# Cross attention and experts: row maxima over two banks, a third bank of sums, fewer routing operations, final additions on POOL

**Profiler page.** The page is one execution under the profiler, slowest core; times in us unless marked ns, Lnnn a source line. Parts: engine busy times, 40 slices in busy tenths (PEclk is TensorE's granted clock), DMA queues, the critical chain, the costliest instruction groups (busy, mean ns, idle before and its releaser), DMA issues.

```text
span 270.3 us, 5756 instructions
## 1 busy us (share of the span) xinstructions
PE 250.0 (92%) x1661; PEld 194.1 (72%) x1661; DVE 199.9 (74%) x697; ACT 152.3 (56%) x356; POOL 157.0 (58%) x260
## 2 busy tenths in 40 slices
PE   7979899999999998999998679787999999999894
PEld 7856466576666666565655559677999999999884
DVE  2898768577777879889878766751677788777876
ACT  2636799787758777586767332321555545455340
POOL 3597854347971775888267770550366676666630
PEclk9999999999999999999999998999999999999999
DMA  6999991680009794010001110177559689594655
GB/s 185 384 356 395 396 409 63 65 90 2 0 0 143 253 393 154 21 55 8 1 9 52 51 39 10 32 245 208 160 146 297 206 262 306 155 287 162 172 178 197
DMA packets 28494, 44.24 MB, mean 164 GB/s; under 512 B 2752, under 2 KB 16064, under 8 KB 28464
## 3 DMA queue, kind: packets, MB, share of 16 engines
q1 hardware_dynamic: 21808, 36.57, 40.5%
q0 software_dynamic: 6656, 7.31, 12.6%
HBM read 27.05 MB, written 14.73 MB: 155 GB/s over the span
## 4 chain that ended last, share of the span: by engine, by line
PE 72%; DVE 15%; ACT 4%; issue 4%; POOL 2%; DMA 2%; DVEq 0%; ACTq 0%; POOLq 0%
PE ps L1719 8%; PE ps L1725 8%; PE ps L1736 8%; PE ps L1357 7%; PE ps L1383 6%; PE ps L1394 5%; PE ps L1398 4%; PE ps L1300 4%; PE ps L1634 4%; PE ps L1302 3%; PE ps L1301 3%; PE ps L1355 3%; PE ps L1381 2%; PE ps L1705 2%; DVE mpad L600 2%
## 5 line engine op out<-in xcount | busy, mean ns | idle before, releaser
L600 DVE TENSOR_REDUCE mpad<-ps 128x2 f32<-128x312 f32 x128 | 55.6, 475 | 18.4 <-PE ps L1357 18.2
L1058 POOL DMA_INDIRECT result_rows<-yo,dest x47 | 44.9, 955 | 34.3 <-DVE yo L833 33.7
L1125 ACT ACTIVATE pf<-ps 128x512 f32<-128x512 f32 x80 | 45.8, 594 | 17.1 <-PE ps L1383 9.8
L939 POOL DMA_INDIRECT slot_rows<-xr,slot x32 | 31.2, 975 | 20.3 <-DVE slot L500 11.2
L874 POOL TENSOR_SCALAR ks<-k_stack,cst 128x160 fp32r<-128x160 f32 x64 | 29.9, 479 | 21.5 <-DVE k_stack L572 21.4
L1357 PE MATMUL ps<-ks,qs 96*128 96x312 f32 x128 | 40.3, 380 | 1.1 <-DVE mpad L600 0.9
L1383 PE MATMUL ps<-qs,ks 128*128 128x512 f32 x64 | 31.7, 519 | 0.5 <-ACT pf L1125 0.5
L1285 ACT ACTIVATE e_s<-ps,wu 128x128 f32<-128x128 f32 x62 | 19.4, 363 | 21.8 <-PE ps L1719 21.8
L1357 PEld LDWEIGHTS ps<-ks,qs 96*128 96x128 f32 x128 | 24.1, 194 | 9.7 <-issue 5.4
L1736 PE MATMUL ps<-wd,e_h 128*128 (+1 forms) x188 | 28.6, 276 | 0.7 <-DVE yo L833 0.7
L1736 PEld LDWEIGHTS ps<-wd,e_h 128*128 128x128 f32 x188 | 24.7, 192 | 0.9 <-issue 0.9
(11 more groups left out here) (197 smaller groups left out, 581.2 us busy)
## 6 DMA issues: line engine op xcount, KB each, us to landing
wu<-w_biased SPq DMA_DIRECT2D x31, 322.0 KB, 3.7
wr<-w_up SPq DMA_DIRECT2D x1, 5152.0 KB, 25.4
w_biased<-wr SPq DMA_DIRECT2D x1, 5152.0 KB, 15.7
slot_rows<-zero SPq DMA_DIRECT2D x1, 3120.0 KB, 27.4
xg<-slot_rows SPq DMA_DIRECT2D x12, 260.0 KB
wd<-w_down SPq DMA_DIRECT2D x1, 2048.0 KB, 12.3
xo<-result_rows SPq DMA_DIRECT2D x3, 512.0 KB, 6.7
xs<-bor POOLq DMA_DIRECT2D x1, 1024.0 KB, 11.3
```

The source lines that it names most:

```text
L600: dve.tensor_reduce(mpad[:, m % 2, step // 2 * 2 + i, 2 * a:2 * a + 2], ps[:, KS_ + i, 0:2 * SKM].rearrange("p (c k) -> p c k", c=2), AX.X ...
L939: pool.indirect_dma_start(out=slot_dram[:, :], out_offset=bass.IndirectOffsetOnAxis(ap=slot[:, k, t:t + 1], axis=0), in_=xr[k][:, t, :], i ...
L1058: pool.indirect_dma_start(out=result_dram[:, :], out_offset=bass.IndirectOffsetOnAxis(ap=dest[:, n:n + 1], axis=0), in_=yo[:, n % RO, :], ...
L1125: act.activation(pf[:, n % RP, :], ps[:, ST_ + n % 2, :], ACT.Exp, scale=DK ** -0.5).then_inc(exp_done, 1)
```

**Timings so far.**

| what | value |
| --- | --- |
| time, median of 3 (lowest, highest) | 272.49 us (271.0, 272.62) |
| time of the profiled execution | 272.06 us |
| its span | 270.3 us |
| busy: TensorE, VectorE, POOL, ScalarE | 250.0, 199.9, 157.0, 152.3 us |
| granted TensorE clock, mean | 0.994 |

**Reference program.**

```python
def _L0_xattn_ref(Q, K, V, Wq, bq, Wk, bk, Wv, bv, Wo, bo, attn_mask):
    N_HEADS, D_K = 16, 8
    q, k, v = (project with bias, split in 16 heads of 8)
    scores = jnp.einsum('bhqd,bhkd->bhqk', q, k) / jnp.sqrt(jnp.float32(D_K))
    scores = jnp.where(attn_mask[None, None] == 0, -jnp.inf, scores)
    attn = jax.nn.softmax(scores, axis=-1)
    out = jnp.einsum('bhqk,bhkd->bhqd', attn, v).transpose(0, 2, 1, 3).reshape(Bq, Lq, D)
    return out @ Wo.T + bo

def _L0_ffn_ref(x, Wg, W1, b1, W11, b11, W2, b2, Ws1, bs1, Ws11, bs11, Ws2, bs2):
    E, H, K = 16, 256, 2                       # 16 experts, 2 per row; shared width 512
    logits = xf @ Wg
    _, topi = jax.lax.top_k(logits, K)
    gates = softmax over the two picked logits, 0 elsewhere
    for e in range(E):
        h = jax.nn.silu(xf @ W1[e] + b1[e]) * (xf @ W11[e] + b11[e])
        y = y + (h @ W2[e] + b2[e]) * gates[:, e, None]
    z = jax.nn.silu(xf @ Ws1 + bs1) * (xf @ Ws11 + bs11) @ Ws2 + bs2
    return y + z

# x (4, 512, 128), ctx_1024 (4, 154, 128), mask (512, 154)
x = x + _L0_xattn_ref(_layernorm(x), ctx_1024, ctx_1024, ..., mask)
x = x + _L0_ffn_ref(_layernorm(x), ...)
```

**Patch.**

`row_max` reduces both banks with one instruction in the second and fourth step of each group (in the first and third it stays at one instruction for each bank). The logits' two parts are added by one reduction; the slots use two buffers `base` and `thr` that already hold the block offset, and both choices are handled by one product and one reduction. The shared sums get a third bank (7), so that batch 2 no longer waits for the addition of batch 0, and the first turning of the routed rows (`turn_first`) waits for the addition of batch 0 alone; the first two products `down` wait for the other two. At the end POOL adds the results of pieces 0 and 2, VectorE those of pieces 1, 3 and 4, and the stores go in the order 1, 0, 2, 3, 4. Besides, the order within each engine's program is another in every batch (on TensorE, VectorE, ScalarE and POOL): for example the logits of the batch before come ahead of `scores(b, 3, 1)`, and the last turning of the outputs ahead of the shared products. The diff is cut to the parts named; of the new orders it has those of TensorE at the end of a batch and beside the shared expert.

```diff
-        AB_, SUM_ = 2, (0, 6)
+        AB_, SUM_ = 2, (0, 6, 7)
...
-            for i, (t, count) in enumerate(PIECES):
-                sp.wait_ge(out_done, i + 1)
+            for i, done, count in ((1, out_done, 1), (0, pool_added, 1), (2, pool_added, 2), (3, out_done, 2),
+                                   (4, out_done, 3)):
+                sp.wait_ge(done, count)
+                t, count = PIECES[i]
...
-                parts = ps[:, M_, 0:2 * QT * NE].rearrange("p (t a e) -> p t a e", a=2, e=NE)
-                link(dve.tensor_copy(lg[:, tiles, :], parts[:, :, 0, :]))
-                dve.tensor_tensor(lg[:, tiles, :], parts[:, :, 1, :], lg[:, tiles, :], ALU.add).then_inc(lg_done, 1)
+                parts = ps[:, M_, 0:2 * QT * NE].rearrange("p (t a e) -> p t e a", a=2, e=NE)
+                dve.tensor_reduce(lg[:, tiles, :], parts, AX.X, ALU.add).then_inc(lg_done, 1)
...
                     link(dve.tensor_tensor(q_jump[:, b, :], q_new[:, b, :], q_last[:, b, :], ALU.subtract))
-                    link(dve.tensor_tensor(piece[:, :, :], piece[:, :, :], per_row(q_jump[:, b, :]), ALU.mult))
-                    link(dve.tensor_tensor(piece[:, :, :], piece[:, :, :], per_row(q_last[:, b, :]), ALU.add))
-                    link(dve.scalar_tensor_tensor(out=rank[:, :, :], in0=piece[:, :, :], scalar=float(P),
-                                                  in1=rank[:, :, :], op0=ALU.mult, op1=ALU.add))
+                    link(dve.scalar_tensor_tensor(out=piece[:, :, :], in0=piece[:, :, :], scalar=float(P),
+                                                  in1=per_row(q_jump[:, b, :]), op0=ALU.mult, op1=ALU.mult))
+                    link(dve.tensor_tensor(rank[:, :, :], piece[:, :, :], rank[:, :, :], ALU.add))
                 else:
-                    for k, one in enumerate((one1, one2)):
-                        link(dve.tensor_tensor(scr2[:, tiles, :], one[:, tiles, :], rank[:, :, :], ALU.mult))
-                        link(dve.tensor_reduce(slot_f[:, k, tiles], scr2[:, tiles, :], AX.X, ALU.add))
+                    link(dve.tensor_tensor(scr2[:, :, :, :], one[:, :, tiles, :],
+                                           rank[:, :, :].unsqueeze(1).to_broadcast([P, 2, QT, NE]), ALU.mult))
+                    link(dve.tensor_reduce(slot_f[:, :, tiles], scr2[:, :, :, :], AX.X, ALU.add))
                     dve.tensor_copy(slot[:, :, tiles], slot_f[:, :, tiles]).then_inc(slots_done, 1)
...
-                dve.tensor_scalar(thr[:, b + 1, :], nb[:, b + 1, :], float(P), None, ALU.mult)
+                dve.tensor_scalar(kept[:, :], nb[:, b + 1, :], float(P), None, ALU.mult)
                 link(dve.scalar_tensor_tensor(out=q_step[:, :], in0=delta[:, b, :], scalar=0.0, in1=q_jump[:, b, :],
                                               op0=ALU.is_gt, op1=ALU.mult))
                 link(dve.tensor_tensor(q_last[:, b + 1, :], q_last[:, b, :], q_step[:, :], ALU.add))
+                for v, part in ((base, cum[:, b + 1, :]), (thr, kept[:, :])):
+                    last = dve.scalar_tensor_tensor(out=v[:, b + 1, :], in0=q_last[:, b + 1, :], scalar=float(P),
+                                                    in1=part, op0=ALU.mult, op1=ALU.add)
+                link(last)
...
             def row_max(b, m, step):
 
                 a = step % 2
+                if step in (1, 3):
+                    reach(dve, smax_mm, b, 32, 8 * m + 2 * step + 2)
+                    dve.tensor_reduce(mpad[:, m % 2, step // 2 * 2:step // 2 * 2 + 2, 2 * a:2 * a + 2],
+                                      ps[:, KS_:KS_ + 2, 0:2 * SKM].rearrange("p i (c k) -> p i c k", c=2),
+                                      AX.X, ALU.max, negate=True).then_inc(max_done, 2)
+                    return
...
-                dve.tensor_tensor(rows, ps[:, SUM_[c % 2], :].rearrange("p (q d) -> p q d", q=QT), rows,
+                dve.tensor_tensor(rows, ps[:, SUM_[c], :].rearrange("p (q d) -> p q d", q=QT), rows,
...
-            def add_results(i):
+            def add_results(i, k):
 
                 t, count = PIECES[i]
                 dve.wait_ge(ld_r[i], 16)
                 rows = xs[:, t:t + count, :]
-                link(dve.tensor_tensor(rows, rows, xo[:, t:t + count, 0, :], ALU.add))
-                return dve.tensor_tensor(rows, rows, xo[:, t:t + count, 1, :], ALU.add)
-
-            for c in range(B - 1):
-                linear_half(EARLY + c)
-                add_results(c).then_inc(out_done, 1)
-            linear_half(EARLY + B - 1)
+                return dve.tensor_tensor(rows, rows, xo[:, t:t + count, k, :], ALU.add)
+
+            linear_half(EARLY)
+            linear_half(EARLY + 1)
+            add_results(1, 0).then_inc(first_added, 1)
+            linear_half(EARLY + 2)
+            dve.wait_ge(first_added, 1)
+            add_results(1, 1).then_inc(out_done, 1)
+            linear_half(EARLY + 3)
             for i in range(B - 1, len(PIECES)):
-                link(add_results(i))
                 t, count = PIECES[i]
                 q = t % QT
                 dve.wait_ge(w2_mm, QT * (B - 1) + q + count)
-                dve.tensor_tensor(xs[:, t:t + count, :], xs[:, t:t + count, :],
-                                  ps[:, last_bank(q):last_bank(q) + count, 0:D],
-                                  ALU.add).then_inc(out_done, 1)
+                link(dve.tensor_tensor(xs[:, t:t + count, :], xs[:, t:t + count, :],
+                                       ps[:, last_bank(q):last_bank(q) + count, 0:D], ALU.add))
+            for i in range(B - 1, len(PIECES)):
+                link(add_results(i, 0))
+                add_results(i, 1).then_inc(out_done, 1)
...
+            for k, i in enumerate((0, 2)):
+                t, count = PIECES[i]
+                pool.wait_ge(ld_r[i], 16)
+                rows = xs[:, t:t + count, :]
+                pool.tensor_tensor(rows, rows, xo[:, t:t + count, 0, :], ALU.add).then_inc(half_added, 1)
+                pool.wait_ge(half_added, k + 1)
+                pool.tensor_tensor(rows, rows, xo[:, t:t + count, 1, :], ALU.add).then_inc(pool_added, 1)
...
                 scores(b, 3, 0)
+                if b:
+                    logits(b, -1)
+                scores(b, 3, 1)
                 if not last:
                     score_rows(b, 4, 2)
-                scores(b, 3, 1)
                 for t in range(1, 5):
                     weighted(b, 2, t)
+
+                scores(b, 3, 2)
                 if not last:
                     score_rows(b, 4, 3)
-                if b:
-                    logits(b, -1)
-
-                scores(b, 3, 2)
+                scores(b, 3, 3)
+                weighted(b, 3, 0)
+                scores(b, 3, 4)
+                if b == 0:
+                    turn_block(3)
+                if not last:
+                    turn_max(b, 4)
+                    score_rows(b, 5, 0)
+                if last:
+                    rank_rows(b - 1)
+                for t in range(1, 5):
+                    weighted(b, 3, t)
                 if last:
                     pe.wait_ge(w_split, 4)
                     pe.wait_ge(max_done, 32 * B)
                     first_half(0, 0)
-                scores(b, 3, 3)
-                weighted(b, 3, 0)
-                scores(b, 3, 4)
-                if not last:
-                    turn_max(b, 4)
-                if last:
-                    rank_rows(b - 1)
-                if b == 0:
-                    turn_block(3)
-                if not last:
-                    score_rows(b, 5, 0)
-                for t in range(1, 5):
-                    weighted(b, 3, t)
-                if not last:
+                if not last:
+                    scores(b, 4, 0)
                     values(b, 1)
                 if last:
                     first_half(0, 1)
                 if not last:
-                    scores(b, 4, 0)
                     scores(b, 4, 1)
...
             def second(c, tiles):
                 pe.wait_ge(h_done, 4 * c + 4)
-                reach(pe, x2_done, 0, 0, c - 1)
+                if c == B - 2:
+                    reach(pe, turned_lo, 0, 0, B)
                 for q in tiles:
                     for u in range(4):
-                        last = pe.matmul(ps[:, SUM_[c % 2], P * q:P * q + P],
+                        last = pe.matmul(ps[:, SUM_[c], P * q:P * q + P],
                                          f_h[:, (4 * c + u) % RF, P * q:P * q + P],
                                          w_raw[:, u // 2, 2 * H + P * (u % 2):2 * H + P * (u % 2) + P],
                                          start=u == 0, stop=u == 3)
                     last.then_inc(w2_mm, 1)
 
+            def turn_rows(g):
+
+                pe.wait_ge(ld_g[g % 2], 16 + 16 * (g // 2))
+                if g >= 2:
+                    pe.wait_ge(xgt_done, g - 1)
+                for j in range(4):
```

(100 more changed lines are left out.)

198 lines of the change are left out of this document (84 added, 114 removed).

**Effect.** New time over old: 1.0094, so slower.

The changed kernel took 275.14 us (median of 4 runs, 273.1 to 277.22), the kernel before 271.75 us (4 runs, 270.94 to 272.62): a ratio of 1.0094, 95% interval 1.0052 to 1.0137, so 0.9 per cent slower. The medians alone would give 1.0125; the ratio counts fast executions only and leaves out the one of 277.22 us. The profiled execution of the changed kernel took 273.1 us with a span of 271.3 us, 1.0 us more than the span before.

What follows compares the result with a forecast made beforehand. TensorE was taken to set the pace through attention and routed experts, with gains only at the joints where VectorE's chain releases it. 2.0 + 0.7 + 1.1 + 0.4 = 4.2 us off 272.5 gave 268.3 us, range 264.8 to 272.3.

Steps and rivals of the forecast that it cites:

- POOL does its additions in time for the last stores: At the end: POOL's four additions at about 1.27 us each, 5.1 us from about 258.5, precede the last stores.
- three shorter intervals at the end: Last linear halves, 1.98 us apart, against 1.45 us for TensorE's six products: 1.6 us less, 1.1 us remaining.
- The coarser handoff: Attention's row maxima: TensorE waits some 0.2 us at each of 32 merged reductions; 275.9 us; slower by over 1%: 0.08.
- Attention, 0.4 us: From 40 to 140 us, TensorE sets the pace: gain of nothing to 1 us, entered in the sum as 0.4.
- The stretch from 140 to 180 us: Shorter VectorE routing chain (some 0.7 us less, twice), earlier logits and shared products filling TensorE's gaps: 2.0 us gained.
- The wait for the shared sums, 0.7 us: Before the experts: the 0.8 us wait goes, as the third bank lets the first turning need only batch 0; 0.7 us.

**Why the prediction was wrong.**

I forecast 268.3 us, 4.2 us less, and gave slower by over 1% a chance of 0.08. The kernel became 0.9 per cent slower (275.14 for 271.75 us, ratio 1.0094, interval 1.0052 to 1.0137), outside the range of 264.8 to 272.3. **The main cause is the end: POOL's additions make POOL's last instruction end 4.4 us later (264.39 us, for 259.95 before), and POOL's closing drain, which ends 6.65 to 6.67 us behind that instruction, then ends the program.** With the additions given back to VectorE and the old order of stores the changed kernel took 272.12 instead of 275.35 us on the same chip (ratio to the kernel before 1.0002 instead of 1.0116); with POOL's additions alone brought into the kernel before, that kernel became 0.67 per cent slower. The merged row maxima have a second, smaller share: without them the changed kernel stood at 1.0028, and without both at 0.9977. Whichever of the two is taken out first, the end gives more (1.14 per cent for 0.88, then 0.51 for 0.25), but the shares overlap and are not known to better than that.

- **That POOL does its additions in time for the last stores.** This is the step that failed. They were in time for the stores: POOL finished at 264.39, VectorE at 266.92, SyncE's wait for the last store at 268.9. I priced the work of POOL (5.1 us, measured 6.0 from 258.35) and not its finishing: the drain was in the sum at nothing. POOL's drain ended at 271.06, 2.0 us after SyncE had closed. Eight idle fills of 0.97 us, added behind POOL's last scatter in the kernel before, lengthened the span by 4.2 us in one execution, with nobody waiting for them. The Trainium skill, in "VectorE: DVE Perf Modes", section "The DRAIN you can't avoid", says that the drains of the runtime's opening and closing code take about 12 ns on each of the five engines. Of the drains at the end of this kernel SyncE's took 13 ns, VectorE's 0.46 us, ScalarE's 0.72, TensorE's 2.08 and POOL's 7.97 as recorded. Whether they are the ones that the page means is not shown; what the kernel pays is the measured time.

- **That three shorter intervals at the end give 1.6 us, of which 1.1 remain.** The intervals between the last four linear halves did fall, from 1.98 us to 1.40 and then 1.70. But from the start of the first of these four to VectorE's last addition it took 9.89 us (257.03 to 266.92) where it had taken 9.25 (258.68 to 267.93): 0.6 us more, not 1.1 less. Two things ate it. VectorE's additions of 512 columns took 1.11 us instead of 0.68 to 0.69 where one of POOL's was running as they began, and POOL's took 1.63 and 1.72 us where one of VectorE's was, 1.27 and 1.30 in the others. And VectorE, once ahead, met the 32 closing products of TensorE (3.6 us in the chain), which I had left out, and waited 1.7 us for them. The Trainium skill, in "SBUF — State Buffer", section "Who interferes with whom", says that a VectorE instruction with two SBUF inputs and a POOL instruction that reads SBUF exclude each other. The trace agrees: both inputs of these additions lie in SBUF, and the one that began second ended late. VectorE's of 259.10 ended 0.56 us after POOL's first (259.65), and POOL's second, begun at 259.73, ended 1.15 us after VectorE's (260.21).

- **"The coarser handoff", one reduction that waits for two PSUM banks and frees both late, as the strongest way to the other side, priced at 6.4 us.** As the price of the merging alone this was near: put alone into the old order it cost 1.96 per cent, 5.3 us (7.5 by the medians). I had counted its effect on attention as nothing to a gain, since VectorE isn't the limit. That was the wrong test. Whether VectorE has time to spare doesn't matter where TensorE has only two banks: VectorE must wait for both to be written and TensorE for both to be read. VectorE's idle time before the row maxima rose from 18.4 to 28.9 us there, and TensorE's waits behind them from 2.5 to 7.0 us. In the new order of TensorE the same waits are 3.7 us with the merging and without it, and the merging costs 0.7 to 0.9 us by two like executions (last exponential 144.26 with it, 143.54 without; spans 271.3 and 270.4), but 1.6 us by the medians and 2.4 by the ratios. Where that time is lost is open. The 275.9 us that I gave for this way lies near the measured 275.14 by luck: it had 6.4 us for the maxima, 3 us of gains, and no loss at the end.

- **Attention, 0.4 us.** Right in the net: the last exponential came 0.5 us earlier, made of about 1.2 us won by the orders and 0.7 lost by the merging. Two executions with the same attention program and clock differ by 0.1 us (kernel before) and 0.3 us (changed), so these are rough.

- **The stretch from 140 to 180 us, with the routing of the last batch and the shared expert: 2.0 us.** Mis-sized; it gave 0.15 us. The slots of the last batch were ready 2.7 us earlier (170.03 before, 167.34 after), and the last linear half of this stretch only 0.63 us earlier (181.31 and 180.68), of which 0.5 came from attention. TensorE's idle time between 140 and 180 us fell from 5.8 to 4.9 us only. Its waits moved: 1.4 us at the turning of the outputs and 1.5 us for a linear half before (the 1.9 us that I took for the turning are two waits of the whole run, and 1.4 of them lie here); in the changed kernel 1.1 us for ScalarE one turning earlier, and 1.8 us for VectorE's choice of experts for the last batch, for which TensorE had not waited before. And the last linear half no longer waited for TensorE, whose product in front ended at 179.9 instead of 181.3, but 0.7 us for ScalarE. A part of TensorE's products ran at the lower clock level in both (3.4 us from 161.1 before, from 163.4 after).

- **The wait for the shared sums, 0.7 us.** Right, and 0.3 us too small. From the last linear half to the first product of the experts it took 6.86 us before (181.31 to 188.17) and 5.86 after (180.68 to 186.54): 1.0 us. These three terms together put the experts 1.63 us ahead.

Added up for the two profiled executions: 1.63 us won before the end, 0.62 lost by VectorE's path at the end, and 2.04 lost between VectorE's last addition and the end of the program (2.32 us before, 4.37 after): 1.03 us more, which is the difference of the spans. Against the forecast of 4.2 us less that is 5.2 us, 3.8 of them at the end and 1.5 ahead of it.

The times differ by more than the spans, some 2.5 to 3.2 us, and the pair of profiled executions doesn't show why. One part is the pair itself: the kernel before had 270.3 us there at a mean granted clock of 0.994, and ten other executions of it at 0.992 to 0.994 had 269.1 to 270.6, 269.8 in the mean. The granted clock is another: over the executions of the unaltered changed kernel it was 0.975 and 0.981 in the mean (4 and 10 runs), over those of the kernel before 0.989 (25 and 17 runs) and 0.986 (13). A second profiled execution of the changed kernel with 10.2 us more at the lower level had a span 3.7 us longer. But the two profiled executions of the changed kernel have 2.0 and 3.9 us at the lower level behind TensorE's last product, 0.004 and 0.007 of the mean, which costs nothing. With POOL's additions and the merging both taken out the mean was still 0.981, and the kernel ran 0.2 per cent below the one before (interval 0.6 below to 0.1 above), though at like clock it was mostly the shorter one (268.4 for 271.2 and 271.7 us at 0.987, 269.5 to 269.9 at 0.978 for 272.2 at 0.979; but 269.7 for 269.3 at 0.992). Between 20 and 40 us TensorE is busy 16.7 us of 20 in the changed kernel and 18.8 before. Whether the new orders bring about the lower clock was not tested.

**What to carry to other kernels.**

An engine's last instruction has a price of its own: look up in the trace when each engine's closing drain ends, not only when its work does, and don't give POOL late work unless its last instruction plus the 6.7 us measured here is still ahead of the last store. All these kernels have POOL scatter by indirect DMA; whether the drain is as long in a kernel without was not tested. Merging two handoffs into one saves the engine that merges only its fixed cost, but it takes the overlap away from the engine with just two buffers; price it by the wait on both sides, even where the merging engine is far from busy, and measure it in the order of work in which it will stand (5.3 us in the old order here, 0.7 to 2.4 in the new). When work moves from VectorE to POOL and both read two SBUF inputs, take both durations from rows in which the other is working too.

**What the runs showed of the hardware.**

- POOL's closing drain ended 6.65 to 6.67 us after its last indirect DMA or addition in eight traces of eight, and 6.85 us after the last of the fills. No view of busy time, of waits or of the chain shows it.
- The closing drains of one execution are of very different length as recorded: 13 ns on SyncE, 0.46 us on VectorE, 0.72 us on ScalarE, 2.08 us on TensorE and 7.97 us on POOL in the changed kernel.
- The same additions of 128x512 from SBUF took 0.68 to 0.69 us on VectorE alone and 1.11 where one of POOL's was running as they began; POOL's took 1.27 to 1.31 us, and 1.63 to 1.72 where one of VectorE's was running as they began.
- Executions of one kernel differed by up to 4.5 us of span: 268.7 to 273.2 us at mean clocks from 0.997 to 0.981 in 17 executions of the kernel before. A difference of one per cent between two kernels can be read from a pair of traces only where the stretches at the lower clock level are the same in both.
